# Expert tiles transposed by the DMA, the running sum kept in the output, and a start in another order: one language-model tower on one Trainium2 core

## The chip, the core and the metric

The program runs on one core of a Trainium2 chip. Its engines work side by side: TensorE (PE) multiplies matrices into PSUM, VectorE (DVE) and ScalarE (ACT) work on data in SBUF and PSUM, GpSimd (POOL) does small arithmetic and issues the DMAs that gather, scatter or accumulate, and SyncE (SP) issues plain DMAs. Each engine runs its own instruction list in order, and they wait for each other on semaphores. The metric is the time of one launch in microseconds on the device.

## The reference, cut to what matters

64 sequences of 128 tokens, each token a row of D = 192 float32 numbers, 8192 tokens in all. The steps, in words and in the shape that the kernel uses:

```
h   = combination of problem, skill, correct, segment rows and a position row   # [64, 128, 192]
h   = h + attention(layernorm(h))            # first attention, 12 heads of 64
h   = h + attention(layernorm(h))            # second attention, 12 heads of 16
z   = layernorm(h)
p   = softmax(z @ gate_w.T);  top 2 of 8 experts per token, their gates sum to 1
out = h + sum over the 2 chosen e of  gate_e * ( gelu(z @ w1[e] + b1[e]) @ w2[e] + b2[e] )
```

w1[e] is [192, 768] and w2[e] is [768, 192]. Products are made in float16 parts, a high part and a low rest, so that the sum of several passes has nearly float32 precision.

## The kernel before

It has three stages, each a block of five instruction lists. All loops are made by `pipeline` (L46): an engine's `turn` lists its steps, each with a number of turns that it lies behind, so that in turn t the step `run(step, n)` works on sequence or tile t - n. The order of the `run` lines in a `turn` is the order of the engine's instructions.

**First attention** (`first_attention`, L153). SP loads ids, tables and weights. ACT rounds the weights to float16 (`to_hi`), DVE makes the rest (`to_lo`, L575), all before DVE's loop begins. SP also stores the small table `cs_table` (L313), behind all the weight loads in its queue. POOL waits for the ids and for that table, then for each sequence gathers three blocks of rows (`gather`, L333), adds the position rows (`add_base`, L340), and later takes the reciprocal root of the variance (`rsqrt`, L344 and L346). DVE adds up the embedding (L499, L504) and the statistics (L509, L513), and PE transposes the normalised rows (L640) and projects them (L625).

**Second attention** (`second_attention`). In the same loop it computes the gate, and POOL writes each token's normalised row, already split in float16 parts and with five numbers behind it (its token number, its two experts and two for its gate), to the queues of its two experts in HBM (`enqueue`, L1043, `x_queue`). A row has ROW = 197 words: 192 words that hold 384 float16 numbers, and the five. A queue's end is filled to a whole tile of 256 rows with padding rows from SBUF (`pad_queues`, L1744), whose token numbers point behind the last token, at 256 spare rows of the tensor `total`. SP writes h to `total` (L965). Padding thus adds to rows that nobody reads.

**Experts** (`experts`). 71 tiles of 256 queue rows. SP loads tile j (`load_rows`, L1733 reads the row number, L1734 issues the DMA) into one of two buffers `x_rows`, which are halves of the tile that the rows of the trace call u_stage. PE transposes it with six 128x128 transposes (L2036) into the PSUM bank `bank_x`, and ACT copies that to `xt` (L1929, c_xt). `up` makes 6 chunks of the hidden layer, each of 5 matmuls with 256 columns; ACT applies the gelu (L1941) and rounds (L1935), DVE makes the low part (L1979); `down` takes 6 chunks of 6 matmuls. DVE adds the bias (L1996) and multiplies by the gate (`gate_y`, L2004). POOL reads the destinations (`targets`, L1899) and adds the tile to `total` with two accumulating scatters of 128 rows (`scatter`, L1905). A scatter of tile j waits until those of tile j - 1 have landed, since a token may lie in both. PE's turn t holds, in this order: down 0 of tile t-3, up 4 and 5 of t-2, down 1 and 2, up 0 of t-1, down 3, up 1 and 2, the transposes of tile t, down 4 and 5, up 3.

The raw weights of the experts are loaded into five stages; ACT and DVE split them (`split_high`, `split_low`) at the end of the second stage and in the first turns of this one, each ahead of its first use. When all is added, SP and ACT each copy half of `total` to `out` (L1890, L1964).

What the load of tile j waits for, and what frees PSUM and `xt` for it:

```python
wait(sp, x_filled, j - 1)
wait(sp, dest_ready, j - 1)
wait(sp, meta_ready, j - 1)
table.load_rows(sp, route, j, u)
...
act.wait_ge(x_filled, j + 1)
wait(act, h_filled, HC * (j - 1))
nc.scalar.copy(xt[u % 2][:].rearrange("p k t -> p (k t)"), bank_x.bitcast(F16)[:, 0:3 * TILE]).then_inc(x_ready, 1)
```

## Time and profile before

| | |
|---|---|
| median of 3 runs | 1903.94 us (1903.24 to 1905.28) |
| the profiled execution | 1901.87 us |
| its span, from the first instruction to the last | 1899.8 us |
| first attention | from 0 to about 790 us |
| second attention | to about 1375 us |
| experts | to 1878 us |
| copy of `total` to `out` | from 1878.2 us to the end |

The profile is one execution. Its views give, per engine, busy time; per group of like instructions, the busy time, the mean length and what ended the idle time before; and the chain of waits that leads back from the last instruction. Times of day are microseconds from the start of the span. PE's matmuls overlap each other, so that a matmul's own length is more than its share of the time; the distance from one group's start to the next is what counts. The granted clock is 1.00 (2.4 GHz) in the long stretches of all three stages.

### The profile page before, as it was taken

To read this page: it belongs to the slowest core of one execution; us is meant where nothing else is said; L and a number is where in the kernel's file an instruction comes from. 1 tells how busy PE (TensorE), PEld (TensorE's weight loads), DVE (VectorE), ACT (ScalarE), POOL (GpSimd) and SP (SyncE) were. 2 spreads that over 40 slices of the span, in tenths; PEclk is the share of its full clock that TensorE was granted. 3 is DMA by queue.
4 is the path that set the end of the run, shared out by engine and by line. 5 is a ranking of instruction groups with operands and counts; after the bars stand their busy time and mean duration, and the time that the engine had idled before them with its cause. 6 is when DMAs were issued, how large, how long until landed. Compare 5 with 4: busy or idle time off the path is not lost. (4 is left out here: it accounts for less than half of the span.)

```text
span 1899.8 us, 74589 instructions
## 1 busy us (share of the span) xinstructions
PE 1752.1 (92%) x24416; PEld 1577.0 (83%) x24417; DVE 1416.2 (75%) x4070; ACT 1443.3 (76%) x4100; POOL 1034.2 (54%) x1891
## 2 busy tenths in 40 slices
PE   2999999999999999799999999999389999999992
PEld 2899999999999999588888888887279999999992
DVE  5788888888888888679999989899585555555551
ACT  2777777777777777489999999999487777777771
POOL 4444444444444443137878788887625555555552
PEclk9999999999999999899999999999689999999996
DMA  5111111100111110411122111111354333434435
GB/s 118 31 25 25 26 27 28 25 25 25 25 25 28 28 25 13 86 43 57 53 74 70 35 41 39 37 41 39 81 124 64 61 61 59 61 59 60 60 59 150
DMA packets 89904, 95.44 MB, mean 50 GB/s; under 512 B 21142, under 2 KB 80772, under 8 KB 89639
## 3 DMA queue, kind: packets, MB, share of 16 engines
q0 software_dynamic: 35808, 45.77, 13.2%
q1 hardware_dynamic: 52775, 43.58, 8.8%
q10 hardware_dynamic: 1152, 3.95, 0.7%
q8 instruction: 91, 1.49, 0.3%
q14 instruction: 78, 0.64, 0.1%
HBM read 58.28 MB, written 41.28 MB: 52 GB/s over the span
## 5 line engine op out<-in xcount | busy, mean ns | idle before, releaser
L1905 POOL DMA_INDIRECT total<-y_out,dest x142 | 227.2, 1600 | 236.8 <-DVE y_out L2004 176.8
L1979 DVE TENSOR_TENSOR h_lo<-hf,h_hi 128x256 f16<-128x256 f32 x426 | 173.8, 422 | 156.8 <-ACT h_hi L1935 154.4
L2025 PE MATMUL banks<-c_xt,h_all 128*128 128x256 f16 x2130 | 280.8, 274 | 2.7 <-ACT c_xt L1929 2.1
L1941 ACT ACTIVATE hf<-banks,b 128x256 f32<-128x256 f32 x426 | 202.6, 476 | 98.7 <-DVE h_lo L1979 44.5
L404 ACT ACTIVATE prob<-banks,low 128x128 f32<-128x128 f32 x768 | 220.9, 383 | 35.7 <-DVE low L539 35.7
L2025 PEld LDWEIGHTS banks<-c_xt,h_all 128*128 x2130 | 204.6, 98 | 22.8 <-issue 3.5
L1128 ACT ACTIVATE u_prob<-banks,u_low 128x128 f32<-128x128 f32 x768 | 215.3, 417 | 4.1 <-DVE u_low L1290 4.0
L2025 PE MATMUL banks<-w_hi,h_hi 128*128 x852 | 210.0, 246 | 1.9 <-DVE y_sum L1996 0.7
L2025 PE MATMUL banks<-w_hi,h_lo 128*128 x852 | 209.7, 246 | 0.0
L2025 PE MATMUL banks<-w_lo,h_hi 128*128 x852 | 209.6, 246 | 0.0
L625 PE MATMUL banks<-xt_hi,w_qk_a_hi 128*128 128x128 f16 x768 | 169.1, 220 | 4.1 <-DVE xt_c L527 4.1
L625 PE MATMUL banks<-xt_alo,w_qk_a_hi 128*128 128x128 f16 x768 | 169.0, 220 | 0.0
L625 PE MATMUL banks<-xt_hi,w_qk_a_lo 128*128 128x128 f16 x768 | 169.0, 220 | 0.0
L625 PE MATMUL banks<-xt_b,w_qk_b_hi 128*128 128x128 f16 x768 | 169.0, 220 | 0.0
L625 PE MATMUL banks<-xt_c,w_qk_b_lo 128*128 128x128 f16 x768 | 168.9, 220 | 0.0
L344 POOL TENSOR_SCALAR var_eps<-moments 128x1 f32<-128x1 f32 x64 | 14.8, 231 | 267.4 <-issue 267.4
L1935 ACT CAST h_hi<-hf 128x256 f16<-128x256 f32 x426 | 156.7, 401 | 0.2
L1043 POOL DMA_INDIRECT x_queue<-u_rows,u_slot_now x128 | 133.5, 1043 | 35.0 <-issue 33.6
L1491 PE MATMUL banks<-ident,u_prob 128*128 128x128 f32 x768 | 125.5, 287 | 20.1 <-ACT u_prob L1128 20.1
L539 DVE TENSOR_REDUCE low<-banks 128x6 f32<-128x768 f32 x128 | 120.7, 943 | 1.5 <-PE banks L625 1.5
L544 DVE TENSOR_TENSOR pt_lo<-banks,pt_hi 128x768 f16<-128x768 f32 x128 | 116.2, 948 | 4.0 <-ACT pt_hi L412 3.9
L1491 PEld LDWEIGHTS banks<-ident,u_prob 128*128 128x128 f32 x768 | 81.7, 142 | 36.3 <-ACT u_prob L1128 35.9
(327 smaller groups left out, 6738.3 us busy)
## 6 DMA issues: line engine op xcount, KB each, us to landing
u_stage<-x_queue SPq DMA_DIRECT2D x71, 197.0 KB
total<-h_all SPq DMA_DIRECT2D x64, 96.0 KB
raw_w<-in_L_ffn_w SPq DMA_DIRECT2D x8, 576.0 KB, 13.7
raw_w<-in_L_ffn_w SPq DMA_DIRECT2D x11, 384.0 KB, 11.7
raw_w<-in_L_ffn_w SPq DMA_DIRECT2D x22, 192.0 KB, 12.1
total<-y_out,dest POOLq DMA_INDIRECT x142, 3.5
x_queue<-u_rows,u_slot_now POOLq DMA_INDIRECT x128, 2.7
pair_rows<-cs_table,ids_now POOLq DMA_INDIRECT x64
```

Source lines behind the costliest of these rows:

```text
L404: last = nc.scalar.activation(prob[j][:, x, c, :], bank_st[j][:, x, c * P:(c + 1) * P], ACT.Exp, bias=low[j][:, x, c:c + 1], scale=-1.0)
L539: nc.vector.tensor_reduce(low[j][:], bank_st[j][:, :, 0:HALF].rearrange("p x (c k) -> p x c k", k=P), AX, ALU.min).then_inc(low_ready[j], 1)
L544: nc.vector.tensor_tensor(pt_lo[j][:], bank_st[j][:, :, 0:HALF], pt_hi[j][:], ALU.subtract).then_inc(pt_lo_ready[j], 1)
L625: return nc.tensor.matmul(dst, lhsT, rhs, start=start, stop=stop)
L1043: nc.gpsimd.indirect_dma_start(out=route.x_queue, out_offset=bass.IndirectOffsetOnAxis(ap=slot_now[w][:, i:i + 1].bitcast(U32), axis=0), i ...
L1128: last = nc.scalar.activation(prob[j][:, x, c, :], bank_st[j][:, x, c * P:(c + 1) * P], ACT.Exp, bias=low[j][:, x, c:c + 1], scale=-1.0)
L1491: last = nc.tensor.transpose(bank_st[j][:, x, c * P:(c + 1) * P], prob[j][:, x, c, :], ident[:])
L1905: nc.gpsimd.indirect_dma_start(out=route.total, out_offset=bass.IndirectOffsetOnAxis(ap=dest[u][:, a:a + 1].bitcast(U32), axis=0), in_=y_o ...
L1935: nc.scalar.copy(h_hi[c][:], hf[c][:]).then_inc(h_hi_ready, 1)
L1941: nc.scalar.activation(hf[c][:], bank_h[(HC * u + c) % DEPTH][:, 0:TILE], ACT.Gelu, bias=mix.b1[:, bass.ds(expert[u] * HC + c, 1)], scale= ...
L1979: nc.vector.tensor_tensor(h_lo[c][:], hf[c][:], h_hi[c][:], ALU.subtract).then_inc(h_lo_ready, 1)
L2025: return nc.tensor.matmul(dst, lhsT, rhs, start=start, stop=stop, **k)
```

## The change

The parts:

1. **Experts, the load.** `load_rows` issues two DMAs in place of one: a transposing DMA (`dma_start_transpose`) that brings the 256 rows x 384 float16 numbers as [128, 3, 256] straight into the place from which the matmuls read, and a small one for the five words behind each row (`meta`). PE's transposes, the PSUM bank and ACT's copy go. The buffer of tile j is now read by the matmuls themselves, so the load of tile j waits for the last `up` of tile j - 2 (`h_filled`) in place of the transposes of that tile.
2. **The output.** `total` is the output tensor itself. It has no spare rows, so padding rows get real token numbers and a gate of zero: an expert's 256 padding rows name the first 256 tokens, those that did not choose it first; `pad_places` (DVE) computes where, `keep_padding` (POOL) scatters them to the tensor `pads` in turns 12 to 42 of the second attention, 16 DMAs of 128 rows, one in every second turn, and `pad_queues` copies from `pads`, not from SBUF. The two copies at the end go.
3. **Experts, weights.** The load of a late expert's raw weights stands two turns later in SP's list, the splits one turn later in ACT's and DVE's.
4. **The start.** `cs_table` is stored from ACT's queue as soon as it is made; the first gathers start with the two that don't need it; the rsqrt and copy of sequence 0 stand ahead of the gathers of sequence 1; most of DVE's `to_lo` work moves from ahead of its loop into its first turns, and PE waits for each part where it is used; SP holds back the weights of the second stage until the first rows have been gathered; the two bias rows come in one DMA and one rounding.

The core of the diff:

```diff
-            for r in (64, 96):
-                sp.dma_start(stage_bias[r:r + 1, :], A["L0_attn_qkv_b"][:, 0:QK]).then_inc(wide_loaded, 16)
+            sp.dma_start(stage_bias[64:97, :], A["L0_attn_qkv_b"][:, 0:QK].partition_broadcast(33)).then_inc(wide_loaded, 16)
...
-            sp.wait_ge(cs_ready, 2)
-            sp.dma_start(cs_table, seg_rows[:]).then_inc(cs_stored, 16)
+            for n in range(3):
+                sp.wait_ge(rows_loaded[n][0], 16)
             given.load(nc, sp, A, route)
...
+                start = isinstance(s, int) and s == 0
+                for n in (0, 1, 2) if start else (2, 0, 1):
+                    if start and n == 2:
+                        pool.wait_ge(cs_stored, 16)
...
+            def first_rsqrt(s, u):
+                if isinstance(s, int) and s == 0:
+                    rsqrt_of(s, u)
+                    copy_of(s, u)
...
+                run(first_rsqrt, 1)
                 run(gather, 0)
                 run(rsqrt, 1)
...
+            act.wait_ge(cs_ready, 2)
+            act.dma_start(cs_table, seg_rows[:]).then_inc(cs_stored, 16)
             act.wait_ge(wide_loaded, WIDE)
             to_hi(w_qk.a_hi[:], stage[:, 0, :]).then_inc(weights_ready, 1)
             to_hi(w_qk.b_hi[:], stage[:, 1, :]).then_inc(weights_ready, 1)
-            to_hi(wp_hi[:], stage_p[:]).then_inc(weights_ready, 1)
-            to_hi(bqk_hi[64:65, :], stage_bias[64:65, :]).then_inc(weights_ready, 1)
-            to_hi(bqk_hi[96:97, :], stage_bias[96:97, :]).then_inc(weights_ready, 1)
+            to_hi(bqk_hi[64:97, :], stage_bias[64:97, :]).then_inc(weights_ready, 1)
             act.wait_ge(v_loaded, 48)
             to_hi(w_v.a_hi[:], stage_v[:, 0, :]).then_inc(weights_ready, 1)
             to_hi(w_v.b_hi[:], stage_v[:, 1, :]).then_inc(weights_ready, 1)
+            to_hi(wp_hi[:], stage_p[:]).then_inc(weights_ready, 1)
...
+            def lower_tail(s, u):
+                if not isinstance(s, int) or s > 0:
+                    return
+                dve.wait_ge(weights_ready, 2)
+                to_lo(w_qk.b_lo[0:DB, :], stage[0:DB, 1, :], w_qk.b_hi[0:DB, :]).then_inc(split_step, 1)
+
+            def bias_rows(s, u):
+                if not isinstance(s, int) or s > 0:
+                    return
+                dve.wait_ge(weights_ready, 3)
+                nc.vector.tensor_copy(w_qk.b_lo[64:65, :], bqk_hi[64:65, :]).then_inc(split_step, 1)
+                to_lo(w_qk.b_lo[96:97, :], stage_bias[96:97, :], bqk_hi[96:97, :]).then_inc(split_step, 1)
+
+            def later_weights(s, u):
+                if not isinstance(s, int) or s > 0:
+                    return
+                dve.wait_ge(weights_ready, 5)
+                to_lo(w_v.a_lo[:], stage_v[:, 0, :], w_v.a_hi[:]).then_inc(split_step, 1)
+                to_lo(w_v.b_lo[0:DB, :], stage_v[0:DB, 1, :], w_v.b_hi[0:DB, :]).then_inc(split_step, 1)
+                dve.wait_ge(weights_ready, 6)
+                to_lo(wp_lo[:], stage_p[:], wp_hi[:]).then_inc(split_step, 1)
+                dve.wait_ge(bias_sum, 1)
+                nc.vector.tensor_tensor(bias_out[:], bank_o[0][:, 0:D], bias_out[:], ALU.add).then_inc(split_step, 1)
...
+                run(later_weights, 2)
                 run(ln_aggr, 1)
+                run(lower_tail, 1)
                 run(v_low, 3, 1)
                 run(minima, 3, 1)
                 run(ln_apply, 1)
+                run(bias_rows, 1)
+                run(first_xt_low, 1)
...
+                if isinstance(s, int) and s == 0 and j in (0, 4):
+                    pe.wait_ge(split_step, 4 if j == 0 else 6)
...
-            sp.wait_ge(tokens_ready, 2)
-            for a in range(TILE // P):
-                sp.dma_start(route.total[route.tokens + a * P:route.tokens + (a + 1) * P, :], mix.padding[:, a, 0:D]).then_inc(mix.total_set, 16)
...
+            def keep_padding(s, u):
+
+                n, odd = divmod(s - 12, 2) if isinstance(s, int) else (-1, 1)
+                if odd or not 0 <= n < N_EXP * TILE // P:
+                    return
+                a, e = divmod(n, N_EXP)
+                pool.wait_ge(tokens_ready, 2)
+                pool.wait_ge(pad_step, 4 * (a + 1))
+                nc.gpsimd.indirect_dma_start(
+                    out=route.pads, out_offset=bass.IndirectOffsetOnAxis(ap=pad_now[:, a, e:e + 1].bitcast(U32), axis=0),
+                    in_=mix.padding[:, a, :], in_offset=None).then_inc(mix.pads_stored, 16)
...
+                run(keep_padding, 0)
                 run(second_scale, 4)
                 run(first_scale, 0)
...
-        self.total = nc.dram_tensor("total", [self.tokens + TILE, D], F32, kind="Internal").ap()
+        self.total = out.rearrange("b s d -> (b s) d")
+        self.pads = nc.dram_tensor("pads", [N_EXP * TILE, ROW], F32, kind="Internal").ap()
...
+        self.xt = [stage[:, u, 0:3 * DB * TILE // P].bitcast(F16).rearrange("p (k t) -> p k t", t=TILE) for u in range(2)]
+        self.meta = [stage[:, u, 3 * DB * TILE // P:3 * DB * TILE // P + TILE // P * (ROW - D)].rearrange("p (a d) -> p a d", d=ROW - D)
+                     for u in range(2)]
 
     def load_rows(self, sp, route, j, u):
 
         row = sp.value_load(self.tile_row[0:1, bass.ds(j, 1)], min_val=0, max_val=N_EXP * route.stride - TILE)
-        sp.dma_start(self.x_rows[u % 2], route.x_queue[bass.ds(row, TILE), :].rearrange("(a p) d -> p a d", p=P)
+        sp.dma_start_transpose(self.xt[u % 2], route.x_queue.bitcast(F16)[bass.ds(row, TILE), 0:2 * D]).then_inc(self.xt_loaded[u % 2], 16)
+        sp.dma_start(self.meta[u % 2], route.x_queue[bass.ds(row, TILE), D:ROW].rearrange("(a p) d -> p a d", p=P)
                      ).then_inc(self.x_loaded[u % 2], 16)
 
     FIRST_PADS = 2
...
+        eng.wait_ge(mix.pads_stored, 16 * N_EXP * TILE // P)
         eng.wait_ge(self.end_ready, 1)
         for e in experts:
             end = eng.value_load(self.end_i[0:1, e:e + 1], min_val=0, max_val=N_EXP * route.stride - TILE)
-            eng.dma_start(route.x_queue[bass.ds(end, TILE), :].rearrange("(a p) d -> p a d", p=P), mix.padding[:]
+            eng.dma_start(route.x_queue[bass.ds(end, TILE), :].rearrange("(p a) d -> p (a d)", p=P),
+                          route.pads[e * TILE:(e + 1) * TILE, :].rearrange("(p a) d -> p (a d)", p=P)
                           ).then_inc(self.padded[int(e >= self.FIRST_PADS)], 16)
...
-                wait(sp, x_filled, j - 1)
+                wait(sp, h_filled, HC * (j - 1))
...
-                run(load_expert, -5)
+                run(load_expert, -3)
 
             pipeline(sp, NT, turn, N_EXP, 4)
             sp.wait_ge(y_stored, 32 * NT)
-            sp.dma_start(out_rows[0:HALF_OUT, :].rearrange("(p k) d -> p (k d)", p=P),
-                         route.total[0:HALF_OUT, :].rearrange("(p k) d -> p (k d)", p=P)).then_inc(out_stored, 16)
-            sp.wait_ge(out_stored, 32)
...
-            def take_x(j, u):
-                act.wait_ge(x_filled, j + 1)
-                wait(act, h_filled, HC * (j - 1))
-                nc.scalar.copy(xt[u % 2][:].rearrange("p k t -> p (k t)"), bank_x.bitcast(F16)[:, 0:3 * TILE]).then_inc(x_ready, 1)
...
-                run(split_high, -3)
+                run(split_high, -2)
...
-                run(split_low, -2)
+                run(split_low, -1)
...
-            def transpose_x(j, u):
-                pe.wait_ge(x_loaded[u % 2], 8 * (j - u % 2) + 16)
-                wait(pe, x_ready, j)
-                dst = bank_x.bitcast(F16)
-                for a in range(A2):
-                    for k in range(3):
-                        last = nc.tensor.transpose(dst[:, k * TILE + a * P:k * TILE + (a + 1) * P],
-                                                   x_rows[u % 2][:, a, k * DB:(k + 1) * DB].bitcast(F16), ident16[:])
-                last.then_inc(x_filled, 1)
...
-                    pe.wait_ge(x_ready, j + 1)
+                    pe.wait_ge(xt_loaded[u % 2], 8 * (j - u % 2) + 16)
```

What stands where. SP's list in the loop of the experts, one tile, before:

```order
L1733 ISA
L1733 TENSOR_LOAD tile_row
L1733 ISA x2
L1734 ISA
L1734 DMA u_stage<-x_queue 128x2x197
```

and with the change:

```order
L34 REGISTER_ALU
L1818 ISA
L1818 TENSOR_LOAD tile_row
L1818 ISA x2
L1819 ISA
L1819 DMA_TRANSPOSE u_stage<-x_queue 128x3x256
L1820 ISA
L1820 DMA u_stage<-x_queue 128x2x5
```

The tile's one DMA has become a transposing one of 384 float16 numbers a row with the five words behind it in a DMA of its own.

POOL's list at the start of the first attention, from the first gather on, before:

```order
L330 COPY ids_now<-ids_all 128x3
L333 DMA pair_rows<-cs_table,ids_now 128x192
L333 DMA problem_rows<-in_L_tok_problem_table,ids_now 128x192
L333 DMA skill_rows<-in_L_tok_skill_table,ids_now 128x192
L340 TENSOR_TENSOR pair_rows<-pair_rows,pe_base 128x192
L330 COPY ids_now<-ids_all 128x3
L333 DMA pair_rows<-cs_table,ids_now 128x192
L333 DMA problem_rows<-in_L_tok_problem_table,ids_now 128x192
L333 DMA skill_rows<-in_L_tok_skill_table,ids_now 128x192
L344 TENSOR_SCALAR var_eps<-moments 128x1
L346 TENSOR_TENSOR rstd<-var_eps,half_pow 128x1
```

and with the change:

```order
L328 COPY ids_now<-ids_all 128x3
L334 DMA problem_rows<-in_L_tok_problem_table,ids_now 128x192
L334 DMA skill_rows<-in_L_tok_skill_table,ids_now 128x192
L334 DMA pair_rows<-cs_table,ids_now 128x192
L341 TENSOR_TENSOR pair_rows<-pair_rows,pe_base 128x192
L358 TENSOR_SCALAR var_eps<-moments 128x1
L360 TENSOR_TENSOR rstd<-var_eps,half_pow 128x1
L364 COPY y<-y 128x64
L328 COPY ids_now<-ids_all 128x3
```

The reciprocal root of sequence 0 no longer stands behind the three gathers of sequence 1, and the gather from `cs_table` is the last of the first three.

POOL's list in an even turn of the second attention between 12 and 42, from the two stores of the queue rows on, before:

```order
L1043 DMA x_queue<-u_rows,u_slot_now 67584x197 x2
L988 TENSOR_SCALAR u_var_eps<-u_moments_0 128x1
L990 TENSOR_TENSOR u_rstd_0<-u_var_eps,half_pow 128x1
```

and with the change:

```order
L1101 DMA x_queue<-u_rows,u_slot_now 67584x197 x2
L1092 DMA pads<-padding,u_pad_now 2048x197
L1034 TENSOR_SCALAR u_var_eps<-u_moments_0 128x1
L1036 TENSOR_TENSOR u_rstd_0<-u_var_eps,half_pow 128x1
```

One more scatter stands ahead of the two small operations that the next normalisation waits for.

## Rows read from the trace of the kernel before

**Rows 1.** The page: the span; busy time and share of each engine.
```profile
span 1899.8 us, 74589 instructions
...
PE 1752.1 (92%) x24416; PEld 1577.0 (83%) x24417; DVE 1416.2 (75%) x4070; ACT 1443.3 (76%) x4100; POOL 1034.2 (54%) x1891
```

**Rows 2.** Busy time by stretch: second attention, steady experts, final copy; clock, DMA share.
```profile
900.00:1160.00 260.00, 250.48 (x4142) 220.58 (x4141) 236.39 (x866) 236.93 (x805) 208.40 (x527) 1.00 0.17 53
...
1435.68:1848.97 413.29, 412.43 (x4466) 383.60 (x4464) 232.15 (x685) 325.17 (x807) 215.91 (x187) 1.00 0.40 60
...
1880.00:1900.00 20.00, 0.00 (x0) 0.00 (x0) 0.00 (x0) 0.00 (x0) 0.00 (x0) 0.50 0.79 265
```

**Rows 3.** The last DMA issues in order of time: start, length, queue and line.
```profile
1878.17 0.62 SPq L1890 DMA_DIRECT2D out<-total  x1
1878.17 0.66 ACTq L1964 DMA_DIRECT2D out<-total  x1
```

**Rows 4.** The chain that ended last, experts' steady part: start, length, what.
```profile
1435.85 0.34 PE banks L2036 x6
1436.18 6.25 PE banks L2025 x66
...
1849.14 0.34 PE banks L2036 x6
```

**Rows 5.** Groups of instructions, 1430 to 1850 us: count, busy us, mean ns, idle before.
```profile
L1905 POOL DMA_INDIRECT total<-y_out,dest x127 | 202.1, 1591 | 200.3 <-DVE y_out L2004 151.4 <-issue 26.1 <-DMA total<-y_out,dest 22.8
...
L1929 ACT COPY c_xt<-banks 128x768 f16<-128x768 f16 x64 | 51.2, 800 | 0.1
...
L2036 PE MATMUL banks<-ident,u_stage 128*128 128x128 f16 x378 | 31.4, 219 | 0.0
```

**Rows 6.** The same chain, its tail: the scatters of the last three tiles.
```profile
1860.43 1.69 POOL total L1905
...
1862.42 3.50 DMA total<-y_out,dest
...
1866.70 0.27 POOL total L1905
...
1872.85 1.54 POOL total L1905
```

**Rows 7.** The scatters' line: time from issue to landing of each.
```profile
DMA to landing us min/median/max: 3.3/3.5/5.0
```

**Rows 8.** The same chain at the experts' start: two loads of a tile.
```profile
1385.19 7.29 DMA u_stage<-x_queue
...
1425.24 0.26 SPq L1733
...
1426.32 2.61 DMA u_stage<-x_queue
```

**Rows 9.** DMA traffic from 1605.6 to 1606.9 us, one tile's load alone: packets; queue.
```profile
DMA packets 272, 0.20 MB, mean 155 GB/s; under 512 B 16, under 2 KB 272, under 8 KB 272
```

**Rows 10.** The first 40 us in order of time: start, length, engine, line, what.
```profile
13.87 0.19 DVE L488 CAST ids_all<-idp 128x64 int32<-128x64 f32 x1
...
20.72 1.16 POOL L330 COPY ids_now<-ids_all 128x3 int32<-128x3 int32 x1 [19.02 <-issue]
...
28.42 1.23 POOL L340 TENSOR_TENSOR pair_rows<-pair_rows,pe_base 128x192 f32<-128x192 f32 x1
...
29.12 1.33 DVE L575 SCALAR_TENSOR_TENSOR w_v_b_lo<-stage_v,w_v_b_hi 64x768 f16<-64x768 f32 x1
...
32.57 0.18 DVE L513 BATCH_NORM_AGGREGATE moments<-stats 128x2 f32<-128x6 f32 x1
...
34.98 0.27 POOL L344 TENSOR_SCALAR var_eps<-moments 128x1 f32<-128x1 f32 x1
...
39.36 0.29 PE L625 MATMUL banks<-xt_hi,w_qk_a_hi 128*128 128x128 f16 x1 [1.86 <-DVE xt_c L527]
```

**Rows 11.** Groups of POOL's instructions, 900 to 1160 us.
```profile
L1043 POOL DMA_INDIRECT x_queue<-u_rows,u_slot_now x62 | 64.8, 1045 | 15.0 <-issue 15.0
...
L980 POOL TENSOR_SCALAR u_spread<-u_offset,u_moments 128x3 f32<-128x3 f32 x31 | 9.8, 315 | 21.0 <-issue 21.0
```

More of the change, by code:

```diff
@@ L137, in kept @@
             return sb(n, s, d, later)
-        route = Route(nc, kept, n_seq)
+        route = Route(nc, kept, n_seq, out)
         given = SecondWeights(kept, sem, n_seq)
@@ L353, in add_bias @@
                 pool.wait_ge(y_ready, s + 1)
+                if isinstance(s, int) and s == 0:
+                    pool.wait_ge(split_step, 8)
                 nc.gpsimd.tensor_tensor(h_all[:, seq(s)], h_all[:, seq(s)], bias_out[:], ALU.add).then_inc(bias_added, 1)
             def turn(run):
+                run(first_rsqrt, 1)
                 run(gather, 0)
@@ L519, in ln_apply, with first_xt_low, xt_low_of @@
                                         ALU.subtract, ALU.mult).then_inc(y_ready, 1)
+            def first_xt_low(s, u):
+                if isinstance(s, int) and s == 0:
+                    xt_low_of(s, u)
             def xt_low(s, u):
+                if not isinstance(s, int) or s > 0:
+                    xt_low_of(s, u)
+            def xt_low_of(s, u):
                 dve.wait_ge(xt_hi_ready, s + 1)
@@ new lines, in bias_rows @@
+            def bias_rows(s, u):
+                if not isinstance(s, int) or s > 0:
+                    return
[3 more added lines that the diff above has]
+            def later_weights(s, u):
+                if not isinstance(s, int) or s > 0:
+                    return
[6 more added lines that the diff above has]
+                nc.vector.tensor_tensor(bias_out[:], bank_o[0][:, 0:D], bias_out[:], ALU.add).then_inc(split_step, 1)
@@ L708, in project_out @@
             def project_out(t, u, j):
+                if isinstance(t, int) and t == 0 and j == 0:
+                    pe.wait_ge(split_step, 8)
                 pe.wait_ge(ot_lo_ready[j], t + 1)
@@ L857, in second_attention @@
     slot_f = ring("u_slot_f", [P, 2], F32)
+    after = sb("u_after", [P, TILE // P], F32)
+    pad_base = sb("u_pad_base", [P, N_EXP], F32)
+    pad_f = sb("u_pad_f", [P, N_EXP], F32)
+    pad_now = sb("u_pad_now", [P, TILE // P, N_EXP], I32)
+    pad_consts = sem("b_pad_consts")
+    pad_step = sem("b_pad_step")
     slot_now = ring("u_slot_now", [P, 2], I32)
@@ L1251, in out_bias_row @@
                 dve.wait_ge(mix.consts_loaded, mix.CONSTS)
-                nc.vector.tensor_scalar(mix.padding[:, :, D], mix.rest[:], 0.5, float(route.tokens), ALU.mult, ALU.add).then_inc(tokens_ready, 1)
+                nc.vector.tensor_scalar(mix.padding[:, :, D], mix.rest[:], 0.5, None, ALU.mult).then_inc(tokens_ready, 1)
+                nc.vector.tensor_scalar(after[:], mix.rest[:], -0.5, TILE - 1.0, ALU.mult, ALU.add).then_inc(pad_consts, 1)
+                nc.vector.scalar_tensor_tensor(pad_base[:], given.expert_no[:], float(TILE), mix.start[:], ALU.mult, ALU.add).then_inc(pad_consts, 1)
             def first_stats(s, u):
@@ L1361, in gates, with pad_places @@
                 nc.vector.reciprocal(rows[u][:, FIRST], den[:]).then_inc(gate_ready, 1)
+            def pad_places(t, u):
+                if not isinstance(t, int) or t >= TILE // P:
+                    return
+                dve.wait_ge(place_ready, t + 1)
+                dve.wait_ge(tokens_ready, 2)
+                dve.wait_ge(pad_consts, 2)
+                steps = 4 * t
+                own = after[:, t:t + 1]
+                wait(dve, pad_step, steps)
+                nc.vector.scalar_tensor_tensor(pad_f[:], picked[u % 2][:, 0, :], own, place[u % 2][:], ALU.mult, ALU.subtract).then_inc(pad_step, 1)
+                dve.wait_ge(pad_step, steps + 1)
+                nc.vector.scalar_tensor_tensor(pad_f[:], picked[u % 2][:, 1, :], own, pad_f[:], ALU.mult, ALU.add).then_inc(pad_step, 1)
+                dve.wait_ge(pad_step, steps + 2)
+                nc.vector.scalar_tensor_tensor(pad_f[:], pad_f[:], mix.padding[:, t, D:D + 1], pad_base[:], ALU.add, ALU.add).then_inc(pad_step, 1)
+                dve.wait_ge(pad_step, steps + 3)
+                nc.vector.tensor_copy(pad_now[:, t, :], pad_f[:]).then_inc(pad_step, 1)
             def slots(t, u):
@@ L1394, in turn @@
                 run(row_sums, 4)
+                run(pad_places, 8)
                 run(slots, 8)
@@ L1583, with __init__ @@
 class Route:
-    def __init__(self, nc, sb, n_seq):
+    def __init__(self, nc, sb, n_seq, out):
         self.tokens = n_seq * P
@@ L1954, in turn @@
                 run(h_high, 2, 3)
-                run(take_x, 0)
                 run(gelu, 1, 2)
@@ L2082, in turn @@
                 run(up, 1, 2)
-                run(transpose_x, 0)
                 run(down, 3, 4)
```

51 lines of the change are left out of this document (17 added, 34 removed).

## The prediction

> **What bounds the kernel now.** First the page's busy shares: PE 92%, the others 76% at most [rows 1], so PE sets the pace on average, and the question is in which stretches it does not. The view by stretch tells: in the experts' steady part PE is busy 412.4 of 413.3 us at a granted clock of 1.00, in the second attention 250.5 of 260, and in the last 20 us nothing computes at all while the DMAs are 79% busy [rows 2]. The last issues say what that is: the two copies from total to out, issued at 1878.17 [rows 3]. The chain of waits shows a tile of the experts as 6 transposes on the path, 0.34 us, and 66 matmuls, 6.25 us [rows 4]. From 1435.85 to 1849.14 lie 62 tiles (the group has 378 transposes, 6 a tile, 63 tiles, so 62 distances [rows 5]): 413.3 / 62 = 6.67 us a tile. Last I looked for what runs close behind PE there, and it is the chain of accumulating scatters on POOL, each tile's waiting for the landing of the one before. At the end, where PE no longer feeds it, it runs free: first scatters at 1860.43, 1866.70 and 1872.85 [rows 6], so 6.27 and 6.15 us a tile.
>
> **The copies at the end** go without replacement: span 1899.8 [rows 1] less 1878.17 [rows 3] = **-21.5 us**, taking 0.1 us for the end of the program as it is. The scatters now add into the output, in HBM like total, in the same pieces. Sure to 0.5 us.
>
> **The transposes.** 0.34 us on PE's path in every tile [rows 4] and a copy of 0.80 us on ACT [rows 5], which ACT, busy 325 of 413 us [rows 2], is not bound by. Without them PE's period is 6.67 - 0.34 = 6.33 us. The next late is the scatter chain. Free it needs 6.15 to 6.27 [rows 6], on paper 0.1 us less than PE. But it has no room for DMA traffic: a landing takes 3.3 to 5.0 us, 3.5 in the median [rows 7], and every tenth by which the second scatter lands later is on the chain. Today's load of a tile is 256 packets of a row (the 272 less 16 of 4 bytes, that tell of the landing) [rows 9]; now it is 3 x 256 of 256 bytes and 256 small ones, four times as many, for the same 0.2 MB. And it moves: it waits for the last up of tile j-2 in place of that tile's transposes, so it falls in the time in which the scatters are on their way. Bounds of the period: 6.33, if PE stays the bound, and 6.67 if landings grow by 0.4 us. I take 6.42, nearer the lower end, since the free chain is a measured row and the contention is not. The last 3 of the 71 tiles already run at the chain's pace. 68 x (6.67 - 6.42) = **-17 us** (-23 to 0).
>
> **Is the load in time?** Per pair of tiles, a buffer is filled once: SP wakes and reads the row number, 1.1 us from 1425.24 to the issue at 1426.32 [rows 8]; the load lands L after its issue, today 2.61 [rows 8]; then up 0 to up 5 of the tile use it. These are 10 of the 12 pieces of a turn of PE, about 10/12 x 6.33 = 5.3 us. So the period cannot be under (1.1 + L + 5.3) / 2, which reaches 6.33 at L = 6.3. The trace holds no transposing DMA. Lower bound of L: today's 2.61, since the bytes are the same. Upper bound: three times as much, 7.8, as if every part of the time grew with the large packets' number. I take 3 to 5, since only the part after issue and before landing that moves packets should grow, and 2.61 us holds fixed parts too. Then the load is hidden, with over 1 us to spare. The small DMA queued behind it on SP is needed later, by POOL's targets and DVE's gates, who have a turn more.
>
> The Trainium skill speaks on both sides here. "Advanced Engine Details and Errata", section on the X-Bar Transpose, says that transposing DMAs on trn2 are as fast as regular ones; by that L is near 2.61 and the term stands. "VectorE: DVE Perf Modes", section on the three transpose paths, gives 1309 ns for one 128x128 block by the DMA against 390 by TensorE; six of them in a row would be an estimated L of 7.9 us, a period of 7.1 us and a kernel slower than before. No row here shows either.
>
> **Experts, the first turns.** Here ACT has three rounds of weights beside the tiles, and its copy of 0.80 us goes; tile 2's load, which took 7.29 us behind two experts' raw weights [rows 8], now stands ahead of them. On the other side SP must issue two transposing DMAs before the barrier between the stages, which all engines await. Up to 4.7 gained on the load (7.29 - 2.61), up to 3 lost on the issues: **-2 us** (-6 to +3).
>
> **Second attention.** 16 more scatters on POOL in turns 12 to 42, each 1.05 us long [rows 11] and 0.3 after the one before it, 1.35. POOL is idle (260 - 208.4) / 31 = 1.7 us a turn [rows 2, 11], so its sum still fits, but the new one stands right ahead of the two operations that the normalisation waits for. Nothing lost at the one end, 16 x 1.35 = 22 us at the other. DVE idles (260 - 236.4) / 31 = 0.76 us a turn, PE 0.31 [rows 2]: what passes DVE is 0.6 a time, 9; what passes PE after that 0.3, 5. I take **+6 us**. DVE's eight small operations for the places come once and cost nothing.
>
> **The start.** Ids are ready at 14.06 (13.87 + 0.19), yet POOL starts at 20.72, waiting for cs_table, which was stored behind the weights. From there to the position rows' addition takes 8.93 us (to 29.65), and DVE's loop waits in any case for its weights until 30.45 [rows 10]. Now POOL starts at 14.1, adds by 23.0, and DVE is free: 7.4 us earlier than 30.5. The rsqrt no longer stands behind sequence 1's gathers, 34.98 - 32.75 = 2.2 us [rows 10]. Against that stands DVE's moved work on the weights, operations like the one of 1.33 us [rows 10]: three ahead of the first projection, 4 us, the first of them beside POOL's rsqrt, and two ahead of the value projection, behind which the projections of q and k run. Of 9.6 I keep 6.5: **-6.5 us** (-10 to -3).
>
> **The sum**: -21.5 - 17 - 2 + 6 - 6.5 = -41. The profiled execution took 1901.87 us, so 1861; the median lies 2.1 above it: **1863 us**. It stands on the clock staying at 1.00 in the steady part, which a PE that is busier than now should not change.
>
> **Rivals.** (1) *The scatter chain takes over.* The period doesn't fall, since landings grow by 0.3 us or more beside a load of four times as many packets; for it: the chain's 0.1 us of room; against: DMAs busy 40% only [rows 2]. With a period of 6.55 to 6.75, 8 us gained to 5 lost there, and 1872 to 1885 us; with it goes the case that the second attention loses its 22. (2) *The transposing load is late*, and PE waits for it in every tile, at the first up. It decides from L = 6.3 us on; each further us costs 68 x 0.5 = 34 us. The other terms give 24, so the kernel is slower than before from a period of 6.67 + 24/68 = 7.02, L = 7.6. At the upper bound of 7.8, period 7.1: 1904 + 29 - 24 = 1909; at 10, 1984 - the slower side. For it: nothing in the trace shows such a DMA, and packets are small. Against: today's load needs 2.61 of the 6.3 us. The Trainium skill's 1309 ns a block, above, would put the kernel here. (3) *The start gives nothing*, since sequence 1 and the value projection wait for DVE's moved work: 6 us less, 1869, inside the first case.
>
> **How the numbers follow.** Forecast (period 6.33 to 6.55, load hidden; 1850 to 1872): 0.62, 1863. Rival 1 (1872 to 1890): 0.20. Load partly late, L 6.3 to 7.6 (1870 to 1903): 0.05. Rival 2 beyond that (over 1904): 0.13. The range leaves out rival 2 and the best corner of the first case: 1848 to 1897. A measurement of this kernel can tell 0.2%, 4 us, from no change: faster by more than that 0.85, within 0.02, slower 0.13. The certain 21 us of the copies are what puts so much on one side.
>
> **What would show it.** The last scatter's landing should be the end of the span. In the steady part, the distance of PE's first up of a tile from the next: 6.33 to 6.5, with no wait of PE on the transposing DMA; such waits in every tile mean rival 2, and the issue and landing of that DMA, which stand in the trace, give L. POOL's idle time ended by landings of its own DMA, in most tiles, means rival 1. PE's first projection at 31 to 33 in place of 39.36. In the second attention, the turns with a padding scatter up to 0.6 us longer than the others. The prediction fails above all if one transposing load takes over 6.3 us.

## The result, and the profile after

The changed kernel takes **1920.45 us** in the median of 4 runs (1919.71 to 1922.36), against 1903.59 for the kernel before beside it: ratio **1.0089**, 95% interval 1.0076 to 1.0101. It is 17 us slower; 1863 was forecast, with 1848 to 1897 as the range. The medians and ratios below are of fast runs: two of the ten executions of the run pads_static took 2038.77 and 2213.37 us at a granted clock of 0.83 and 0.74 and are left out. The page of the changed kernel's profiled execution, its span and its busy times, answers to [rows 1]:

```profile
span 1917.7 us, 73663 instructions
...
PE 1756.9 (92%) x23990; PEld 1551.8 (81%) x23991; DVE 1407.8 (73%) x4080; ACT 1390.2 (72%) x4028; POOL 1048.2 (55%) x1907
```

TensorE has 426 instructions less to do (the transposes), yet its span is 17.9 us longer. To see where, I took the start of the same instruction in both traces and cut the span at five of them:

| stretch | before, us | after, us | difference | forecast |
|---|---|---|---|---|
| start to second attention's first scale (POOL u_spread) | 788.6 | 788.4 | -0.2 | -6.5 |
| from there to the table of tiles (DVE t_e) | 583.5 | 604.4 | +20.9 | +6 |
| table to tile 8's output (DVE y_out) | 86.1 | 97.3 | +11.2 | -2 |
| tile 8's output to tile 70's | 407.8 | 413.6 | +5.8 | -17 |
| tile 70's output to the end | 33.8 | 14.0 | -19.8 | -21.5 |

Only the last row came as forecast.

**The second attention.** The stretch from 900 to 1160 us, in which the padding scatters lie, to be read beside the first line of [rows 2] (PE 250.48, DVE 236.39, POOL 208.40):

```profile
900.00:1160.00 260.00, 239.95 (x3877) 209.12 (x3876) 218.88 (x810) 224.34 (x751) 211.22 (x504) 0.99 0.17 55
```

PE, DVE and ACT did less in the same time; POOL alone did more. What DVE waits for in this stretch (total, times, longest), first after, then before:

```profile
DVE u_z L1395 <- POOL u_rstd L1036: 32.1, 28, 2.0
```
```profile
DVE u_z L1334 <- POOL u_rstd L990: 5.0, 14, 0.5
```

And POOL in order of time, over a turn's end with a padding scatter (start, length, engine, line, what, idle before):

```profile
963.97 0.99 POOL L1101 DMA_INDIRECT x_queue<-u_rows,u_slot_now  x1 [0.30 <-issue]
965.26 0.96 POOL L1092 DMA_INDIRECT pads<-padding,u_pad_now  x1 [0.30 <-issue]
966.25 0.26 POOL L1034 TENSOR_SCALAR u_var_eps<-u_moments 128x1 f32<-128x1 f32 x1
966.60 0.58 POOL L1036 TENSOR_TENSOR u_rstd<-u_var_eps,half_pow 128x1 f32<-128x1 f32 x1
967.85 0.31 POOL L1026 TENSOR_SCALAR u_spread<-u_offset,u_moments 128x3 f32<-128x3 f32 x1 [0.67 <-issue]
```

The reader should see the brackets: the listed idle time of POOL is "issue" and comes in short pieces behind its own instructions, 0.9 us at the longest. It waits for no other engine here, before or after, so there is nothing that could absorb a scatter's 0.96 + 0.30 = 1.26 us. From sequence 12 to 42, with 15 further scatters, the lag of u_spread grows from 1.5 to 19.8 us, in steps at every second sequence: 1.22 us a scatter.

The word "issue" alone does not show that. In the first attention of the kernel before, from 100 to 780 us, POOL's idle time before the variance's operation has the same label,

```profile
POOL var_eps L344 <- issue: 249.7, 57, 9.0
```

but there it comes in one piece of some 4.3 us a sequence, POOL is busy 306.6 of 680 us, and PE, busy 677.7, sets the pace.

**The experts.** Groups of 1430 to 1880 us (count, busy us, mean ns, idle before them and its causes):

```profile
L2095 PE MATMUL banks<-u_stage,h_all 128*128 128x256 f16 x1950 | 264.7, 274 | 12.3 <-ACT hf L2016 10.8
...
L2016 ACT ACTIVATE hf<-banks,b 128x256 f32<-128x256 f32 x392 | 186.1, 475 | 152.9 <-DVE h_lo L2049 120.7 <-PE banks L2095 29.7
...
L2049 DVE TENSOR_TENSOR h_lo<-hf,h_hi 128x256 f16<-128x256 f32 x391 | 159.6, 422 | 109.2 <-ACT h_hi L2010 109.1
...
L2055 DVE TENSOR_TENSOR is_first<-u_stage,t_e 128x2 f32<-128x2 f32 x65 | 10.8, 166 | 92.4 <-DMA u_stage<-x_queue 92.4
```

No wait of PE names the transposing DMA. DVE waits 92.4 / 65 = 1.4 us a tile for a load, ACT for DVE's low halves, PE for ACT. One turn in order of time:

```profile
1680.01 1.24 SPq L1819 DMA_TRANSPOSE u_stage<-x_queue  x1
...
1681.45 0.43 SPq L1820 DMA_DIRECT2D u_stage<-x_queue  x1
...
1683.43 0.18 DVE L2055 TENSOR_TENSOR is_first<-u_stage,t_e 128x2 f32<-128x2 f32 x1 [1.29 <-DMA u_stage<-x_queue]
...
1683.94 0.76 DVE L2049 TENSOR_TENSOR h_lo<-hf,h_hi 128x256 f16<-128x256 f32 x2
...
1684.50 0.47 ACT L2016 ACTIVATE hf<-banks,b 128x256 f32<-128x256 f32 x1 [1.75 <-DVE h_lo L2049]
```

SP issues the transposing load for 1.24 us, then the small one for the rows' tails, on which DVE's gates wait: 3.4 us from the first issue to DVE's start. Two low halves stand queued behind that wait, and ACT's gelus wait for them. The DMAs' rate over 1680 to 1683.4 us, in 40 slices of 0.085 us:

```profile
GB/s 0 0 0 0 0 0 0 0 0 0 0 0 0 0 0 27 48 63 105 114 184 211 238 289 289 289 271 139 39 10 10 16 15 14 3 0 0 0 0 63
```

The 0.2 MB are through by slice 29, 29 x 0.085 = 2.5 us after the issue. That isn't yet the landing, which is what L and today's 2.61 [rows 8] mean. The landing is the last of the 16 increments of the load's semaphore: here 2.97 us after the start of the issue, 2.98 in the median of tiles 12 to 67, where the plain load of the kernel before has 2.52. So L is 3.0 us. What follows in the slices, up to slice 35, is the small load; its last recorded increment comes 1.9 us after its own issue in the median.

**The first turns.** From the chain that ended last (start, length, what), beside [rows 8]:

```profile
1408.86 1.23 SPq L1819
...
1410.76 0.46 SPq L114
...
1412.49 6.64 DMA raw_w<-in_L_ffn_w
```

The first raw weights that this stage loads leave at 1410.76, 18 us after the table (1392.8), behind the third tile's rows, where in the kernel before they leave at 1377.49, 5.4 us after it (1372.1). Their loads are 41.5% of the chain from 1405 to 1440.

### The profile page after: what moved, and what is told of

It is laid out like the page before. It is cut to its first block and busy times, and to the rows that moved or that the text cites. A ratio compares the mean times of both kernels' runs of the same rounds, so it can differ in the third digit from the quotient of the medians.

```text
span 1917.7 us, 73663 instructions
## 1 busy us (share of the span) xinstructions
PE 1756.9 (92%) x23990; PEld 1551.8 (81%) x23991; DVE 1407.8 (73%) x4080; ACT 1390.2 (72%) x4028; POOL 1048.2 (55%) x1907
## 5 line engine op out<-in xcount | busy, mean ns | idle before, releaser
L1985 POOL DMA_INDIRECT out<-y_out,dest x142 | 221.1, 1557 | 261.8 <-DVE y_out L2074 207.7
L2095 PE MATMUL banks<-u_stage,h_all 128*128 128x256 f16 x2130 | 291.3, 276 | 26.3 <-ACT hf L2016 14.3
L2095 PEld LDWEIGHTS banks<-u_stage,h_all 128*128 x2130 | 201.8, 99 | 61.9 <-issue 40.3
L1571 PE MATMUL banks<-ident,u_prob 128*128 128x128 f32 x768 | 125.5, 287 | 20.9 <-ACT u_prob L1187 20.5
## 6 DMA issues: line engine op xcount, KB each, us to landing
raw_w<-in_L_ffn_w SPq DMA_DIRECT2D x11, 384.0 KB, 11.2
```

Of the source, the lines that this page charges most:

```text
L1571: last = nc.tensor.transpose(bank_st[j][:, x, c * P:(c + 1) * P], prob[j][:, x, c, :], ident[:])
L1985: nc.gpsimd.indirect_dma_start(out=route.total, out_offset=bass.IndirectOffsetOnAxis(ap=dest[u][:, a:a + 1].bitcast(U32), axis=0), in_=y_o ...
L2095: return nc.tensor.matmul(dst, lhsT, rhs, start=start, stop=stop, **k)
```

## The experiments

Each is timed against the kernel before on the same chip; the interval is 95%.

**Gates later.** DVE makes the gates behind the fourth low half of its turn.

```diff
                 run(h_low, 2, 0)
-                run(gates_of, 0)
                 run(h_low, 2, 1)
                 run(h_low, 2, 2)
                 run(h_low, 2, 3)
+                run(gates_of, 0)
```

> The changed kernel with one move: VectorE makes a tile's gates (its three small operations on the row's tail) behind the fourth low half of its turn, where it stood behind the first. Theory A (the small second load, issued behind the transposing one, lands 3.4 us after the first issue; VectorE waits 1.4 us for it with three low halves queued behind, ScalarE's gelus wait for those and TensorE for the gelus): the turn falls from 6.76 to 6.40 to 6.50 us, so about -17 to -24 us over 68 tiles, 1897 to 1903 us, and VectorE's 92 us of waits for the load go to under 10. Theory B (the transposed rows themselves come late for TensorE, or SyncE's 1.23 us issue sets the turn): nothing moves, 1918 to 1922. Theory C (TensorE's matmuls alone fill 6.6 us): -5 to -10 us.

Measured: 1895.22 us, ratio 0.9959 (0.9941 to 0.9976), 25 us less than the changed kernel. The same groups, 1430 to 1880 us:

```profile
L2095 PE MATMUL banks<-u_stage,h_all 128*128 128x256 f16 x2035 | 267.5, 273 | 3.8 <-ACT hf L2016 3.8
...
L2016 ACT ACTIVATE hf<-banks,b 128x256 f32<-128x256 f32 x409 | 190.9, 474 | 131.3 <-PE banks L2095 65.8 <-DVE h_lo L2049 62.7 <-issue 1.6
...
L2055 DVE TENSOR_TENSOR is_first<-u_stage,t_e 128x2 f32<-128x2 f32 x67 | 11.0, 165 | 36.5 <-DMA u_stage<-x_queue 35.9
```

The period (y_out of tile 20 to tile 60, over 40) is 6.46 us, after 6.79 in the changed kernel and 6.66 before. Theory A holds for the period, and the time lies 2 us under its range, though DVE's wait fell only to 36 us, not under 10; PE's wait for ACT is 3.8 us in place of 12.3. The rows do not say more of why the rest of DVE's wait is harmless. The first turns gained too: 90.6 us from table to tile 8.

**The small load first.** The two DMAs of a tile exchanged in SP's code, the gates where the change has them.

> The changed kernel with the two loads of a tile exchanged: the small one, of the rows' tails, is issued ahead of the transposing one; the gates stay where the change has them, behind the first low half. Theory A (VectorE waits for the small load, which lands 3.4 us after the first issue because 1.24 us of the transposing issue and its packets go ahead of it): the small load lands 1.2 to 1.6 us earlier, VectorE's 92 us of waits fall to under 20, the turn goes from 6.76 to 6.40 to 6.50 us, 1896 to 1903 us. Theory B (the small load takes as long by itself, some 3 us for its 256 packets of 20 bytes): the wait falls by under half, 1908 to 1918 us.

Measured: 1895.04 us, ratio 0.9952 (0.9933 to 0.9971); period 6.47. The time is theory A's, even a little under its range, but the waits fell by under half, as theory B had it (1430 to 1850 us):

```profile
L2055 DVE TENSOR_TENSOR is_first<-u_stage,t_e 128x2 f32<-128x2 f32 x65 | 10.7, 165 | 64.4 <-DMA u_stage<-x_queue 64.3
```

The reason is not B's, a small load that is slow by itself: it lands 1.84 us after its issue. DVE now stands at the gates earlier, 1.0 us after the tile's first issue in the median of tiles 15 to 67 where it was 2.1, and passes them at 2.0 in place of 3.5. Two unlike edits that share only the wait on the small load give the same time. So that wait was the cost, and not its 92 us as such but how late DVE comes away from it with low halves queued behind.

**Transposes by TensorE again.** Only the transposing load undone: rows loaded plain, `transpose_x` and `take_x` back in place (six transposes a tile, not the twelve of the expectation).

> The changed kernel with the transposing load alone undone: plain load of the rows, twelve TensorE transposes a tile and ScalarE's copy as before; everything else of the change stays, the later order of the experts' weights too. Theory A (the transposing load gives nothing in the steady turns, since the wait for the small load takes its place, and the 10 us lost in the first turns are the weights' later order): the turn is 6.63 instead of 6.76 us, -6 to -9 us from the steady part, the first turns stay as late: 1911 to 1915 us. Theory B (the transposing load also delays the first turns, by its place ahead of the weights in SyncE's queue): -14 to -18 us, 1902 to 1906. Theory C (the transposing load gained what the prediction says, and the loss is elsewhere): +10 us or more.

Measured: 1903.90 us, ratio 0.9993 (0.9981 to 1.0006): theory B. The period is 6.66 and the first turns take 87.3 us, where the changed kernel takes 97.3. With the weights in the changed kernel's order they still lose only 1.2 us to the kernel before, so that order alone hurts little. As it stood, the transposing load cost 16.5 us in the medians.

**Padding without scatters.**

```diff
-                run(keep_padding, 0)
...
-                          route.pads[e * TILE:(e + 1) * TILE, :].rearrange("(p a) d -> p (a d)", p=P)
+                          mix.padding[:]
```

> The changed kernel without the 16 scatters that write padding rows in the second attention: the padding rows of the queues come from one fixed block of zero rows that name tokens 0 to 255, so those tokens can have a zero added (and, where two adds meet, an addition of their own lost). Theory A (GpSimd has no idle time in this stage but its own issue gaps, it sets the turn, and each scatter of 0.96 us with its 0.30 us gap lengthens a turn by all of it): 16 x 1.27 = -20 us, 1899 to 1902 us. Theory B, as in the prediction (VectorE sets the turn and its 0.76 us idle a turn take half or more of a scatter): -5 to -9 us, 1911 to 1915.

Measured: 1897.87 us, ratio 0.9971 (0.9956 to 0.9986), 23 us less. From u_spread of sequence 12 to that of 42: 252.5 us before, with 15 more scatters 270.8, and here 251.9. Theory A, and 1 us beyond its range.

**No copies, alone.** The kernel before, with the experts adding into the output.

```diff
-                        in_=y_out[u % 2][:, a, :], in_offset=None, compute_op=ALU.add)
+                        in_=y_out[u % 2][:, a, :], in_offset=None, bounds_check=route.tokens - 1, oob_is_err=False, compute_op=ALU.add)
```

> The kernel before with one part of the change alone: the experts add straight into the output tensor and the two copies at the end are gone. Padding rows keep their token numbers past the last token, and the scatter is told to drop numbers past the last row, so no padding places have to be made. Theory A (the copies stand alone at the end and cost all of their 21.5 us, and a dropped row costs nothing): 1903.4 - 21.5 = 1882 us, 1880 to 1884. Theory B (adding into the output tensor, or the check of the row numbers, slows the scatters): 1885 or more.

Measured: 1881.09 us, ratio 0.9867 (0.9850 to 0.9884). The kernel before was at 1906.05 in these runs, some 2 us above its other medians, so the difference in the medians, 25 (22 to 29 by the interval), says a little too much; the spans say 1899.8 - 1878.9 = 20.9, and the stretch from tile 70's output to the end is 12.5 us in place of 33.8, 21.3 less. Padding rows that name no token are dropped, and neither that nor the other target slows a scatter. The changed kernel, whose padding rows have real tokens, has 14.0 us in that stretch: the chain shows its last scatter landing after 3.56 us, and that of no_copies after 2.68.

**Both costs out.** Gates later, and dropped rows in place of the 16 scatters.

> The changed kernel with both costs taken out: the gates behind the fourth low half, and no padding scatters (the scatter drops row numbers past the last token instead). If the two are independent, as theory A has it (one in the second attention, one in the experts): 1895.2 - 20 to 22 = 1873 to 1875 us. If they overlap (a later start of the experts hid some waits): 1878 or more.

Measured: 1872.91 us, ratio 0.9825 (0.9808 to 0.9841). In the medians that is 48 us less than the changed kernel, and the two alone gave 25 and 23: they add up.

**Weights in the old order, too.**

```diff
-                run(load_expert, -3)
+                run(load_expert, -5)
...
-                run(split_high, -2)
+                run(split_high, -3)
...
-                run(split_low, -1)
+                run(split_low, -2)
```

> As both_fixes, with the experts' weights loaded and split in the order of the kernel before (load five tiles ahead, split three and two ahead, instead of three, two and one). Theory A (part of the first turns' loss, 90.6 us from the table to tile 8 against 86.1 before, is the weights' coming late): 2 to 4 us faster than both_fixes. Theory B (the loads of rows hold SyncE's queue, so the weights are issued no earlier): the same within 1 us.

Measured: 1866.02 us, ratio 0.9786 (0.9769 to 0.9802): theory A, and more than its 2 to 4 us: 6.9 less in the medians, though only 3.3 in the spans of the profiled executions. Table to tile 8 takes 85.3 us in place of 90.6. SP's queue in order of time shows why:

```profile
1376.61 1.34 SPq L1818 DMA_TRANSPOSE u_stage<-x_queue  x1
...
1383.05 0.35 SPq L114 DMA_DIRECT2D raw_w<-in_L_ffn_w  x1
...
1391.24 1.26 SPq L1818 DMA_TRANSPOSE u_stage<-x_queue  x1
```

The first raw weights leave 9.4 us after the table (1373.6), ahead of the third tile's rows. So part of the first turns' loss was the new order, but only beside the transposing load: its place on SP waits for the last up of tile j-2, later than the transposes that the old load waited for, and the weights wait with it.

**The best version, and its start.** The same kernel again with more runs; beside it one with the start of the kernel before.

> The kernel both_weights once more, as the base for the two beside it on the same chip and for a closer interval: 1864 to 1868 us, ratio 0.978 to 0.980.

> As best_again, with the start of the first attention as in the kernel before (order of the first gathers, the store, the split of the weights). Theory A (the start's lead of 7 us at sequence 0 is gone by sequence 2, where the traces of the two kernels differ by 0.2 us, and by 1.0 at sequence 10): +0 to +1.5 us against best_again. The prediction's term: +6.5 us (3 to 10).

Measured: 1865.47 us, ratio 0.9801 (0.9787 to 0.9815), and 1866.34, ratio 0.9801 (0.9787 to 0.9816). The start is worth 0.9 us in the medians, not to be told from nothing. Theory A.

**Short work at the start.** The best version again, and of most weights' low halves only 8 columns are made.

```diff
-                to_lo(w_v.a_lo[:], stage_v[:, 0, :], w_v.a_hi[:]).then_inc(split_step, 1)
+                to_lo(w_v.a_lo[:, 0:8], stage_v[:, 0, 0:8], w_v.a_hi[:, 0:8]).then_inc(split_step, 1)
```

> As best_again, but the low halves of most weights of the first attention (second part of q and k, the bias rows, v and the output projection) are made for 8 columns only and are zero elsewhere, so VectorE's long operations of 0.94 to 1.76 us between 25 and 41 us are short. Theory A (GpSimd's instructions stretch beside those: 1.55 for 0.25, 1.79 for 0.20, 2.72 for 0.95 us, some 3.5 to 4.5 us in its chain of gathers, and that chain ate the start's lead): the embedding of sequence 2 comes 3 to 4 us earlier (40 instead of 43.8), and the run is 2 to 4 us shorter than best_again. Theory B (the stretched GpSimd rows cost nothing, the first turns wait for something else): embedding of sequence 2 at 43 to 44, no change.

POOL in order of time, first in the changed kernel:

```profile
25.40 1.55 POOL L358 TENSOR_SCALAR var_eps<-moments 128x1 f32<-128x1 f32 x1 [2.02 <-DVE moments L531]
...
28.65 1.79 POOL L328 COPY ids_now<-ids_all 128x3 int32<-128x3 int32 x1
...
38.86 2.72 POOL L334 DMA_INDIRECT skill_rows<-in_L_tok_skill_table,ids_now  x1 [0.30 <-issue]
...
43.28 0.58 POOL L341 TENSOR_TENSOR pair_rows<-pair_rows,pe_base 128x192 f32<-128x192 f32 x1
```

beside DVE's long operations there:

```profile
25.13 1.72 DVE L600 SCALAR_TENSOR_TENSOR w_qk_b_lo<-stage,w_qk_b_hi 64x1536 f16<-64x1536 f32 x1
...
28.63 1.75 DVE L600 SCALAR_TENSOR_TENSOR w_qk_b_lo<-stage_bias,bqk_hi 1x1536 f16<-1x1536 f32 x1
...
39.41 1.34 DVE L600 SCALAR_TENSOR_TENSOR wp_lo<-stage_p,wp_hi 128x1152 f16<-128x1152 f32 x1
```

and POOL with the short ones:

```profile
25.70 0.25 POOL L359 TENSOR_SCALAR var_eps<-moments 128x1 f32<-128x1 f32 x1 [2.45 <-DVE moments L532]
...
27.34 0.18 POOL L329 COPY ids_now<-ids_all 128x3 int32<-128x3 int32 x1
...
35.95 0.94 POOL L335 DMA_INDIRECT skill_rows<-in_L_tok_skill_table,ids_now  x1 [0.30 <-issue]
...
38.59 0.58 POOL L342 TENSOR_TENSOR pair_rows<-pair_rows,pe_base 128x192 f32<-128x192 f32 x1
```

The first two stretched rows end 0.10 and 0.06 us after DVE's operations beside them; the third ends at 41.58, 0.83 us behind the end of DVE's at 40.75. All three shrink with those. In best_again five rows of this chain are longer than here, by 1.30, 0.31, 1.61, 0.52 and 0.87 us, 4.6 in all, and the embedding of sequence 2 comes at 39.3 us here, 4.6 earlier: the stretched rows are the whole difference. The second attention still begins 3.4 us earlier. That much of A is shown. Of the run's time it is not: 1864.61 us, 0.9 below best_again, where A had 2 to 4. In the profiled execution the lead is lost in one step, between u_spread of sequences 24 (989.9 us) and 26 (1010.2): PE, busy 9.7 of the 10 us before 990, has a granted clock of 0.72 from there to 1000 us and of 0.94 to 1010, so some 7 us at the lower level, 1.2 GHz, where best_again has 1.00 throughout. So what the edit is worth to the end isn't settled.

**Gathers first.** In the changed kernel, sequence 1's gathers ahead of sequence 0's rsqrt.

> The changed kernel with one move in GpSimd's first turns: sequence 1's gathers stand ahead of sequence 0's rsqrt again, as in the kernel before. Theory A (GpSimd's chain of gathers sets the first attention from its first turn, and it began only 1.0 us earlier than before since the rsqrt of sequence 0, which waits for VectorE, stood ahead of the gathers): the gathers of sequence 1 begin 4 to 5 us earlier (ids_now at 23.5 to 24.5 instead of 28.65), and the whole run is 3 to 5 us shorter, 1915 to 1917. Theory B (something else sets the first turns: the split of the weights on VectorE, or TensorE): 0 to -1 us, 1919 to 1921.

Measured: 1920.34 us, against 1920.45: nothing, theory B. Sequence 1's ids are at hand at 25.08 in place of 28.65, and POOL stands at the same instruction (the addition for sequence 2) at 43.20, in the changed kernel at 43.28: three of its rows have stretched, to 2.04, 2.17 and 3.02 us. The order of POOL's chain is not what costs; with start_narrow, the work of DVE beside it is.

## Why the prediction failed

The measured 1920 us lies where rival 2 was to put the kernel, but rival 2's mechanism did not come, and no rival named DVE's wait for the small load.

**Copies, -21.5: right.** no_copies gives 20.9 in the spans and 21.3 in the stretch at the end.

**Second attention, +6 of 0 to 22: wrong end.** The step that failed: "DVE idles ... 0.76 us a turn ...: what passes DVE is 0.6 a time". It took the 1.7 us a turn that POOL is not busy for room. But most of that time is its issue gaps, which the rows of [rows 11] said: 15.0 and 21.0 us of idle in 62 and 31 short pieces, all "issue". Busy time and these gaps together left POOL next to no room, and the idle time of DVE and PE was no buffer for a chain that runs through POOL itself. The price was 1.22 us a scatter, of the 1.35 worked out, all of it on the path: 16 of them are 19.5 of the 20.9 us. The sign that the prediction named, turns up to 0.6 us longer, came twice as large.

**Is the load in time: right, and beside the point.** L is 3.0 us, the lower end of "3 to 5", and in the steady part PE never waits for it. Six blocks landing within 3.0 us, against 2.5 for the plain load, speak for the Trainium skill's "Advanced Engine Details and Errata", section X-Bar Transpose (as fast as regular DMAs), to within half a microsecond, and against reading the 1309 ns a block of "VectorE: DVE Perf Modes" as a price paid six times over. Rival 2 fell.

**The step that failed in the experts** is its last sentence: "The small DMA queued behind it on SP is needed later, by POOL's targets and DVE's gates, who have a turn more." POOL's have; DVE's gates for tile j stand in turn j itself, behind the first low half of its turn, with the others queued behind. The code and the order said so, and I did not follow the second DMA to its readers. In the kernel before one load served both and went out earlier, after the transposes of tile j-2, and DVE waited 6.4 us for it in the whole run; in the changed kernel 94.8. gates_late and small_first show that this wait is what made the period 6.79 in place of 6.46, 0.33 us a tile.

**Transposes, -17: the mechanism right once the wait is gone, the size a little too large.** Without that wait the period is 6.46, so 0.20 us a tile instead of 0.25: 68 x 0.20 = -13.6. As changed it was +5.8, over 62 tiles. start_before and no_copies differ in little but the transposing load with its gates later, 0.9801 against 0.9867: 12.6 us. Rival 1, longer landings, did not come: the profile's page has 3.5 us for the scatters' landing before and after. Yet its sign is there in the repaired kernel, without longer landings: in both_weights, 1430 to 1850 us, 137.5 of the 201.7 us that POOL idles ahead of the scatters is ended by landings,

```profile
L1982 POOL DMA_INDIRECT out<-y_out,dest x131 | 206.5, 1576 | 201.7 <-DMA out<-y_out,dest 137.5 <-DVE y_out L2071 38.2 <-issue 25.9
```

while PE is busy 296.0 of 300 us there (1500 to 1800). The scatter chain is next, not yet the bound.

**First turns, -2: wrong, +11.2.** I counted tile 2's load going ahead of the weights as a gain and not the weights going behind it as a loss. Of the 11.2 us the gates' place made 6.7 (97.3 to 90.6) and the weights' order 5.3 (90.6 to 85.3), together 12.0, a little more than was lost. In pe_rows the same order stands beside plain loads and costs 1.2.

**Start, -6.5: wrong, -0.2.** Sequence 0 came as forecast: its moments at 25.03 for 32.57, the first projection at 31.20 for 39.36, inside "31 to 33". But what the next stage gets is set by POOL's chain to sequence 2, as start_narrow shows, and that stands at 43.28 in the changed kernel and 43.48 before. Rival 3, "since sequence 1 and the value projection wait for DVE's moved work", named the right work and the wrong victim: the victim was POOL, which first waits 2.02 us for the moments and is then stretched by DVE's operations beside it.

The steps repaired, the kernel comes to 1865.47 us, 2 us from the forecast; that is partly luck, since two terms of the sum that it lacks, the padding's +6 and the start's -6.5, cancel.

## What to carry to other kernels

Before you let an engine's idle time absorb new work, look at what ended it and in what pieces it comes: short gaps behind the engine's own instructions, the same in every turn, are no room (POOL in the second attention, 80% busy, took 1.22 of 1.26 us a scatter onto the path), while one long piece a turn may be, whatever its label. When one transfer is split in two, follow the second to each reader, to the place of the wait in that engine's order and to what is queued behind it. A load that waits for a later event holds back everything behind it on its queue. Where a start is to be shortened, follow the lead to the third or fourth turn of the pipeline, not to the first result.

## What the runs showed of the hardware

- A transposing DMA of 256 rows of 384 float16 numbers lands 2.98 us after the start of its issue in the median, the plain load of the same rows 2.52 us. It holds SP's queue for 1.23 us, that plain load for 0.38 and the small one of the same tile for 0.43:

```profile
L1819 SPq DMA_TRANSPOSE u_stage<-x_queue x71: 1229/1234/1913, 1396.1 to 1884.0; - x71
```

- POOL's instructions stretch beside DVE's long operations that read two operands from SBUF: 0.25 to 1.55, 0.18 to 1.79, 0.95 to 2.72 us, the issue of a gather as well as arithmetic. The Trainium skill's "SBUF — State Buffer", section "SBUF: two separate sides", describes the port pair that the two share as "an exclusive lock, not a bandwidth split", held for a whole instruction; the rows that end with DVE's operation, 0.10 and 0.06 us behind it, agree with it.
- A scatter that drops row numbers beyond a bound costs no more than one without: from tile 20's output to tile 60's is 266.3 us before and 266.7 in no_copies. That dropped rows are why the last scatters of no_copies land sooner is likely, and not shown by a run of its own.
